# Two tiles in one instruction: the splits into high and low parts, and two of the sums, in the 1024x1024 layers of a decoder layer

**Profiler page.** How to read it: one execution, slowest core, us unless ns; L and a number is a source line. 1 busy time by engine, 2 the same in 40 slices (tenths; PEclk the granted TensorE clock), 3 DMA queues, 4 the chain that set the end, 5 groups by cost and what they waited for, 6 DMA issues and landing times.

```text
span 374.7 us, 5044 instructions
## 1 busy us (share of the span) xinstructions
PE 359.7 (96%) x1772; PEld 299.6 (80%) x1772; DVE 279.1 (74%) x562; ACT 234.3 (63%) x417; POOL 68.7 (18%) x105
## 2 busy tenths in 40 slices
PE   8999997999996999999999999999999999999993
PEld 4888796778785788888888997778888888888892
DVE  3358877789997389776677649977949968666775
ACT  2044465686566596867859327548778677785821
POOL 1302462355042010011001021000011001000023
PEclk9999999999999799999999999999999999999998
DMA  7996881549587648757964412304674965870002
GB/s 237 331 255 244 299 323 62 146 134 172 167 322 216 178 114 266 195 181 225 267 174 132 156 66 76 113 3 132 203 229 137 276 194 154 261 229 2 0 30 90
DMA packets 27903, 65.47 MB, mean 175 GB/s; under 512 B 2209, under 2 KB 2914, under 8 KB 27490
## 3 DMA queue, kind: packets, MB, share of 16 engines
q0 software_dynamic: 17632, 36.70, 36.5%
q1 hardware_dynamic: 9170, 26.81, 20.5%
q10 hardware_dynamic: 1072, 1.59, 1.2%
HBM read 52.51 MB, written 8.39 MB: 163 GB/s over the span
## 4 chain that ended last, share of the span: by engine, by line
PE 85%; DVE 7%; ACT 3%; DMA 2%; issue 2%; SPq 0%; POOLq 0%; POOL 0%; DVEq 0%; ACTq 0%
PE ps L1408 55%; PE ps L1368 11%; PE ps L1429 7%; PE ps L1277 3%; DMA wout<-in_wout 2%; PE ps L1335 2%; PE ps L1290 2%; DVE stats L855 2%; PE ps L1240 1%; PE ps L1236 1%; PE ps L1260 1%; DVE R L1035 1%; ACT R L668 1%; DVE RT L996 1%; PE ps L1299 1%
## 5 line engine op out<-in xcount | busy, mean ns | idle before, releaser
L1408 PE MATMUL ps<-Z_hi,a_blk 128*128 128x512 f32 x448 | 176.3, 394 | 3.3 <-issue 3.3
L1408 PE MATMUL ps<-Z_lo,a_blk 128*128 128x512 f32 x448 | 175.8, 392 | 0.0
L988 DVE TENSOR_TENSOR Z_lo<-R,Z_hi 128x512 fp32r<-128x512 f32 x128 | 81.6, 693 | 49.8 <-ACT Z_hi L646 49.8
L1408 PEld LDWEIGHTS ps<-Z_hi,a_blk 128*128 128x128 f32 x448 | 85.1, 190 | 22.2 <-issue 4.4
L1408 PEld LDWEIGHTS ps<-Z_lo,a_blk 128*128 128x128 f32 x448 | 85.1, 190 | 17.8
L646 ACT CAST Z_hi<-R 128x512 fp32r<-128x512 f32 x128 | 70.3, 620 | 4.7 <-DVE R L1035 4.6
L699 ACT ACTIVATE R<-ps,scales 128x512 f32<-128x512 f32 x48 | 31.1, 686 | 16.6 <-PE ps L1408 16.6
L509 POOL DMA_DIRECT2D a_blk<-weight_sums x16 | 14.1, 881 | 114.5 <-PE ps L1408 114.0
L1035 DVE SCALAR_TENSOR_TENSOR R<-ps,scales,R 128x512 f32<-128x512 f32 x32 | 23.7, 745 | 10.6 <-ACT R L668 10.6
L668 ACT ACTIVATE R<-ps,scales 128x512 f32<-128x512 f32 x32 | 21.9, 688 | 15.0 <-PE ps L1368 14.9
L1429 PE MATMUL ps<-W_out,Z_hi 128*128 128x256 f32 x128 | 30.9, 283 | 0.0
(11 more groups left out here) (116 smaller groups left out, 478.2 us busy)
## 6 DMA issues: line engine op xcount, KB each, us to landing
a_blk<-weight_sums POOLq DMA_DIRECT2D x16, 1024.0 KB, 5.6
a_blk<-in_ffn_w POOLq DMA_DIRECT2D x12, 1024.0 KB, 6.1
w_orig<-in_ffn_w SPq DMA_DIRECT2D x32, 352.0 KB, 3.3
prep<-in_ffn_w POOLq DMA_DIRECT2D x8, 512.0 KB, 8.4
weight_sums<-prep SPq DMA_DIRECT2D x2, 2048.0 KB, 8.7
W<-in_ffn_w POOLq DMA_DIRECT2D x1, 2048.0 KB, 9.0
x2T_kept_rows<-x2T_all SPq DMA_DIRECT2D x4, 512.0 KB, 3.8
xT<-in_x_feat SPq DMA_DIRECT2D x3, 512.0 KB, 10.3
```

The source lines that it names most:

```text
L988: nc.vector.tensor_tensor(Z[z][1][:, k, :], raw[:, k, :], Z[z][0][:, k, :].bitcast(F32), ALU.subtract).then_inc(z_ready[z], 1)
L1408: mm = nc.tensor.matmul(ps[:, banks[m], :], a[:, k, m * P:(m + 1) * P], z[part][:, k, :], start=(FRESH[p] and k == 0 and part == 0), stop= ...
```

**Timings so far.**

| before | |
|---|---|
| time, median of 3 (range) | 373.4 us (373.38 to 373.56) |
| profiled execution: time, span | 376.4 us, 374.7 us |
| mean granted clock of TensorE | 0.988 of full speed |
| TensorE (PE) matmul busy | 359.7 us (96%) |
| VectorE (DVE) busy, instructions | 279.1 us (74%), 562 |
| ScalarE (ACT) busy, instructions | 234.3 us (63%), 417 |
| GpSimd (POOL) busy | 68.7 us (18%) |
| chain that ended last, by engine | PE 85%, DVE 7%, ACT 3%, DMA 2%, issue 2% |
| chain, hidden-layer matmuls (L1408) | 55% |

**Task.**

```python
def _L0_ffn_ref(x, w1_w, w1_s, w2_w, w2_s, h1_w, h1_s, h2_w, h2_s, w3_w, w3_s):
    h = jax.nn.silu(_tlin(x, w1_w, w1_s)) * _tlin(x, w2_w, w2_s)    # 256 -> 1024
    h = jax.nn.gelu(_tlin(h, h1_w, h1_s), approximate=False)        # 1024 -> 1024
    h = jax.nn.gelu(_tlin(h, h2_w, h2_s), approximate=False)        # 1024 -> 1024
    return _tlin(h, w3_w, w3_s)                                     # 1024 -> 256
```

**Modification.**

`hi`, `lo`, and the sums T3 and T4 take two neighbouring tiles in one instruction, 128x1024 in place of 128x512. Each waits for the later of its two inputs and raises its semaphore by two when both tiles are done. This holds everywhere in `hidden`; the gate stage keeps one tile per instruction, and so do the sums T1 and T2. The hunks left out repeat the two loops shown at the end for the other operands.

```diff
 C11, C22, C12, C21 = 0, HALF, 2 * HALF, 3 * HALF
 Z_SLOTS = 4
 A_SLOTS = 3
+PAIR = 2
...
-            def hi(s, u, raw, k):
+            def hi(s, u, raw, k, tiles=1):
                 if k == 0:
                     wait_z_free(act, s, u)
-                nc.scalar.copy(Z[z_of(s, u)][0][:, k, :], raw[:, k, :]).then_inc(z_hi[z_of(s, u)], 1)
-
-            def gated_hi(s, u, raw, k, slot):
-                act.wait_ge(gate_made, GATE_SLOTS * s + slot + 1)
-                hi(s, u, raw, k)
-
-            def summed_hi(layer, t, raw, k):
-                act.wait_ge(t_made[t], HALF * layer + k + 1)
-                hi(layer // 2, STEPS * (layer % 2) + t, raw, k)
-
-            def gelu_hi(layer, block, s, u, raw, k):
-                act.wait_ge(gelu_made, 4 * HALF * layer + block + k + 1)
-                hi(s, u, raw, k)
+                nc.scalar.copy(Z[z_of(s, u)][0][:, k:k + tiles, :], raw[:, k:k + tiles, :]).then_inc(z_hi[z_of(s, u)], tiles)
+
+            def gated_hi(s, u, raw, k, slot, tiles=1):
+                act.wait_ge(gate_made, GATE_SLOTS * s + slot + tiles)
+                hi(s, u, raw, k, tiles)
+
+            def summed_hi(layer, t, raw, k, tiles=1):
+                act.wait_ge(t_made[t], HALF * layer + k + tiles)
+                hi(layer // 2, STEPS * (layer % 2) + t, raw, k, tiles)
+
+            def gelu_hi(layer, block, s, u, raw, k, tiles=1):
+                act.wait_ge(gelu_made, 4 * HALF * layer + block + k + tiles)
+                hi(s, u, raw, k, tiles)
...
-                for k in range(HALF):
-                    summed_hi(layer, T1, R11, k)
+                for k in range(0, HALF, PAIR):
+                    summed_hi(layer, T1, R11, k, PAIR)
...
-            def lo(s, u, raw, k):
-                z = z_of(s, u)
-                dve.wait_ge(z_hi[z], HALF * z_uses(s, u) + k + 1)
-                nc.vector.tensor_tensor(Z[z][1][:, k, :], raw[:, k, :], Z[z][0][:, k, :].bitcast(F32),
-                                        ALU.subtract).then_inc(z_ready[z], 1)
+            def lo(s, u, raw, k, tiles=1):
+                z, ks = z_of(s, u), slice(k, k + tiles)
+                dve.wait_ge(z_hi[z], HALF * z_uses(s, u) + k + tiles)
+                nc.vector.tensor_tensor(Z[z][1][:, ks, :], raw[:, ks, :], Z[z][0][:, ks, :].bitcast(F32),
+                                        ALU.subtract).then_inc(z_ready[z], tiles)
...
             def sum_T3(layer, k):
-                nc.vector.tensor_tensor(R12[:, k, :], R22[:, k, :], R12[:, k, :], ALU.subtract).then_inc(t_made[T3], 1)
+                ks = slice(k, k + PAIR)
+                nc.vector.tensor_tensor(R12[:, ks, :], R22[:, ks, :], R12[:, ks, :], ALU.subtract).then_inc(t_made[T3], PAIR)
 
             def sum_T4(layer, k):
                 s, l = divmod(layer, 2)
-                wait_z_ready(dve, s, STEPS * l + B21, k + 1)
-                dve.wait_ge(t_made[T2], HALF * layer + k + 1)
-                nc.vector.tensor_tensor(R21[:, k, :], R21[:, k, :], RT2[:, k, :], ALU.subtract).then_inc(t_made[T4], 1)
+                ks = slice(k, k + PAIR)
+                wait_z_ready(dve, s, STEPS * l + B21, k + PAIR)
+                dve.wait_ge(t_made[T2], HALF * layer + k + PAIR)
+                nc.vector.tensor_tensor(R21[:, ks, :], R21[:, ks, :], RT2[:, ks, :], ALU.subtract).then_inc(t_made[T4], PAIR)
...
                 look(0)
-                for k in range(HALF):
-                    lo(s, op + T1, R11, k)
-                for k in range(HALF):
+                for k in range(0, HALF, PAIR):
+                    lo(s, op + T1, R11, k, PAIR)
+                for k in range(0, HALF, PAIR):
                     if k == 0:
                         dve.wait_ge(t_made[T1], HALF * (layer + 1))
                     sum_T3(layer, k)
-                for k in range(HALF):
+                for k in range(0, HALF, PAIR):
                     sum_T4(layer, k)
                 look(1)
 
-                for k in range(HALF):
-                    lo(s, op + T3, R12, k)
+                for k in range(0, HALF, PAIR):
+                    lo(s, op + T3, R12, k, PAIR)
                 if layer == 0:
                     second_moments(CHUNKS - 1)
                 look(2)
...
```

More of the change, by code:

```diff
@@ L716, in hidden @@
                 if l:
-                    for k in range(HALF):
-                        gelu_hi(layer - 1, C21, s, op + B21, R21, k)
+                    for k in range(0, HALF, PAIR):
+                        gelu_hi(layer - 1, C21, s, op + B21, R21, k, PAIR)
                 round_looks(0)
@@ L735, in hidden @@
                     nc.scalar.copy(U2[:, m, :], ps[:, X[m], :]).then_inc(u2_made, 1)
-                for k in range(HALF):
-                    summed_hi(layer, T3, R12, k)
+                for k in range(0, HALF, PAIR):
+                    summed_hi(layer, T3, R12, k, PAIR)
                 if layer == 0:
@@ L743, in hidden @@
                     gelu_bank(C11, m, 2, Y[m], R11, T1)
-                for k in range(HALF):
+                for k in range(0, HALF, PAIR):
                     if l:
-                        gelu_hi(layer - 1, C22, s, op + B22, R22, k)
+                        gelu_hi(layer - 1, C22, s, op + B22, R22, k, PAIR)
                     else:
-                        gated_hi(s, op + B22, R22, k, 3 * HALF + k)
+                        gated_hi(s, op + B22, R22, k, 3 * HALF + k, PAIR)
                 round_looks(3)
@@ L755, in hidden @@
                     nc.scalar.copy(R22[:, m, :], ps[:, Y[m], :]).then_inc(p5_copied, 1)
-                for k in range(HALF):
-                    summed_hi(layer, T4, R21, k)
-                for k in range(HALF):
-                    gelu_hi(layer, C11, s, C11_OUT if l else STEPS + B11, R11, k)
+                for k in range(0, HALF, PAIR):
+                    summed_hi(layer, T4, R21, k, PAIR)
+                for k in range(0, HALF, PAIR):
+                    gelu_hi(layer, C11, s, C11_OUT if l else STEPS + B11, R11, k, PAIR)
                 if layer == 0:
@@ L771, in hidden @@
                 if l:
[L772 to L775, removed]
-                else:
-                    for k in range(HALF):
-                        summed_hi(layer + 1, T2, RT2, k)
+                    for k in range(0, HALF, PAIR):
+                        gelu_hi(layer, C22, s, C22_OUT, R22, k, PAIR)
+                    for k in range(0, HALF, PAIR):
+                        gelu_hi(layer, C12, s, C12_OUT, R12, k, PAIR)
+                else:
+                    for k in range(0, HALF, PAIR):
+                        summed_hi(layer + 1, T2, RT2, k, PAIR)
                 round_looks(6)
@@ L1089, in hidden @@
                 if l:
-                    for k in range(HALF):
-                        lo(s, op + B21, R21, k)
+                    for k in range(0, HALF, PAIR):
+                        lo(s, op + B21, R21, k, PAIR)
                 if layer == 0:
@@ L1112, in hidden @@
                 look(2)
-                for k in range(HALF):
-                    lo(s, op + B22, R22, k)
+                for k in range(0, HALF, PAIR):
+                    lo(s, op + B22, R22, k, PAIR)
                 look(3)
-                for k in range(HALF):
-                    lo(s, op + T4, R21, k)
+                for k in range(0, HALF, PAIR):
+                    lo(s, op + T4, R21, k, PAIR)
                 for m in range(HALF - 1):
@@ L1124, in hidden @@
                 c22_and_u4(HALF - 1)
-                for k in range(HALF):
-                    lo(s, C11_OUT if l else STEPS + B11, R11, k)
+                for k in range(0, HALF, PAIR):
+                    lo(s, C11_OUT if l else STEPS + B11, R11, k, PAIR)
                 look(5)
@@ L1132, in hidden @@
                 if l:
[L1133 to L1136, removed]
+                    for k in range(0, HALF, PAIR):
+                        lo(s, C22_OUT, R22, k, PAIR)
+                    for k in range(0, HALF, PAIR):
+                        lo(s, C12_OUT, R12, k, PAIR)
                 else:
@@ L1141, in hidden @@
                         sum_T2(layer + 1, k)
-                    for k in range(HALF):
-                        lo(s, STEPS + T2, RT2, k)
+                    for k in range(0, HALF, PAIR):
+                        lo(s, STEPS + T2, RT2, k, PAIR)
                 look(6)
```

**Outcome.** About level: a run takes 0.47% more time than it did.

The changed kernel took 376.78 us (375.81 to 377.98, 17 executions) against 375.08 us of the kernel before (373.31 to 376.76, 17 executions that include the three first shown). The ratio is 1.0047, 95% interval 1.0026 to 1.0068: slower by 1.7 us. My forecast was 373.3 us and no change.

The account below looks back on a forecast made before the run. TensorE was taken to set the time in the hidden layers. The sum was 373.4 + 0 - at most 0.3 us of small waits = 373.3 us, with 372.7 to 374.1 us holding it 8 times in 10.

Parts of the forecast that it names:

- The splits are not what TensorE waits for: Hidden layers: TensorE sets the time; VectorE idled 49.8 us before its subtractions for ScalarE's copies, so splits wait for others.
- no new wait: Hidden layers: an operand's first tile is ready up to 1.3 us later, but most operands are split one to two steps ahead.
- 52 instructions fewer on ScalarE and 68 on VectorE: Hidden layers: the change removes these instructions, so both engines shed some microseconds, none of it on the path.
- The sum as written: Whole kernel: 373.4 + 0 - at most 0.3 us of small waits = 373.3 us.
- The strongest way to a loss that I named: Coarser hand-over puts a tile's delay, 0.6 us, on the path in each of four layers: 375.8 us; slower by over 0.2%: 0.11.
- the one gap of TensorE: First hidden-layer pass: 3.27 us until the first gelu ends, held by a weight comparison's late DMA; predicted to stay.
- nothing ahead of that load is touched: Before the weight comparison's DMA in the hidden layers: the edit changes nothing, so the gap and slow matmuls stay.
- this term: Change in TensorE's one gap and the slow matmuls behind it, in the hidden layers: 0 us.

**Why the prediction was wrong.**

**What it had right.** I forecast 373.3 us, no change. The splits are not what TensorE waits for, and working on two tiles at a time puts no new wait into the steps of the hidden layers. Shown by moving one weight comparison away from the first gelu, which takes the one gap out: the kernel took 370.26 us before the change and 370.13 us with it. ScalarE and VectorE shed 4.4 and 4.7 us of work off the path. I had counted 52 instructions fewer on ScalarE and 68 on VectorE; it is 56 and 72, since I left out the splits of one sum (T2), which read another buffer. The sum as written, 373.4 us less at most 0.3 us, gives 373.1 to 373.4 us, of which I took 373.3. The strongest way to a loss that I named, a tile's delay in each layer for 375.8 us, was not the one that happened.

**The step that failed.** I found the one gap of TensorE, 3.27 us in front of the fourth step of the first hidden layer, traced it to a DMA load that a weight comparison waits for, and then wrote that nothing ahead of that load is touched, so the gap and the slow matmuls behind it stay. In the sum this term stood at 0; it came to 1.0 us of gap and, by the estimate below, 0.8 us of slower matmuls. I had followed semaphores only. The instructions changed on VectorE run beside GpSimd's work, and GpSimd issues a transfer that shares the DMA engines with that load.

**The main cause.** VectorE's subtractions of 128x1024, 1.2 us each and back to back, hold GpSimd's operations longer than those of 128x512 did. GpSimd computed the factors of a layer norm in four small operations that took 2.9 us from start to end before and 4.4 us after; the 1 MB weight block issued behind them left at 112.47 us in place of 111.00 us; the comparison's load, issued near 114 us, landed 5.2 us after its issue in place of 4.0 us; the first gelu and TensorE followed, with a gap of 4.30 us in place of 3.27 us. Shown both ways: with only four double instructions there (eight of 128x512 joined) the kernel before took 377.02 us against 375.15 us without them, with a gap of 4.35 us, all of the loss; with only those four taken apart again the changed kernel took 375.29 us with a gap of 3.09 us, a ratio of 1.0001 to the kernel before. And with the weight comparison moved behind the first gelu, GpSimd was held just as long, and the change cost nothing (370.13 against 370.26 us).

The Trainium skill has the first link. SBUF — State Buffer, "SBUF: two separate sides", says of the port pair that VectorE and GpSimd share that "whichever [...] starts first gets the pair for the whole instruction", and counts VectorE operations with two SBUF inputs among those that take it, against a GpSimd operation that reads SBUF. The traces agree: 0.48 us for the first small operation beside instructions of 0.6 us, 1.02 us beside those of 1.2 us, 0.2 us beside an idle VectorE. They show that GpSimd is held; that it is this port is the page's word. The sentence does not cover the longest hold: with the block issued ahead of the small operations the first of them took 5.33 us, as long as the whole row of double instructions took to end.

**The second link, the DMA.** In every trace the load landed 0.8 to 0.9 us behind the block, whenever either had been issued:

| run | block issued | block landed | load issued | load landed | gap |
|---|---|---|---|---|---|
| changed, block ahead of the small operations | 110.55 us | 6.0 us later | 113.83 us | 3.5 us later | 5.45 us (the norm on ScalarE came late) |
| changed, the four double instructions taken apart | 110.83 us | 6.1 us later | 113.93 us | 3.8 us later | 3.09 us |
| before | 111.00 us | 6.3 us later | 114.14 us | 4.0 us later | 3.27 us |
| changed | 112.47 us | 5.7 us later | 113.83 us | 5.2 us later | 4.30 us |
| before, with the four double instructions | 113.17 us | 5.8 us later | 114.57 us | 5.2 us later | 4.35 us |

The block's landing comes from the same table of DMA issues, before and after:

```profile
a_blk<-weight_sums POOLq DMA_DIRECT2D x1, 1024.0 KB, 6.3
...
a_blk<-weight_sums POOLq DMA_DIRECT2D x1, 1024.0 KB, 5.7
```

So the load's landing follows the block's issue, and the double instructions do not slow the block on its way: it needs 5.7 us with them and 6.3 us without. The first row has all the double instructions and the shortest load, so they do not delay the load in another way either. The traffic of the two queues shows the same. The load's queue moved 0.32 MB in the microsecond from 116 us before and in that from 117 us after, each time as the block's queue ran dry (0.09 MB). Why the load comes out behind the block and does not share evenly with it, no run here shows.

**The size: how 1.0 us of gap became 1.7 us of time.** The rest is TensorE's clock behind the gap. In the 2.78 us after the gap of the changed kernel the windows (length, busy time and count by engine, then granted clock, DMA share and GB/s) show half clock, 1.2 GHz, and then 2.4 GHz:

```profile
121.92:124.70 2.78, 2.78 (x7) 2.20 (x8) 0.11 (x1) 2.78 (x5) 0.00 (x0) 0.50 1.14 339
124.70:203.36 78.66, 78.66 (x349) 65.17 (x348) 57.74 (x79) 58.89 (x84) 8.06 (x10) 1.00 0.67 195
```

In the second pass a matmul takes 101.79/448 = 0.227 us, so the 352 behind the gap would take 80.0 us at full clock; they took 81.44 us here, a loss of 1.4 us, and 82.79 us in the profiled execution of the kernel before, a loss of 2.8 us. The other traces lie at and between these: 1.4 us with the four double instructions alone (gap 4.35 us), 1.7 us with the four taken apart (gap 3.09 us), 2.4 us with the block issued first (gap 5.45 us). The loss thus does not follow the length of the gap, and is not the same from trace to trace.

The sum with it, from the kernels without a gap: before, 370.26 + 3.27 = 373.5 us without a slow stretch, which is the shortest seen (373.31 us), and 376.3 us with the long one; after, 370.13 + 4.30 + 1.4 = 375.8 us, the traced execution and the shortest seen (375.81 us), and 377.2 us with a long one.

The kernel before thus sometimes passes its gap with no clock loss; of 17 executions of the changed kernel none did. The mean granted clock of each execution bears this out, though no trace of a short one was taken: it is 0.995 or 0.996 in three executions of the kernel before at 373.5 to 373.8 us, as in the kernels without a gap (0.994 to 0.998), and 0.987 to 0.993 in its longer ones; in the changed kernel it never passes 0.992. If the gap has its traced length in every execution, the medians leave 375.08 - 373.5 = 1.6 us of clock before and 376.78 - 374.4 = 2.4 us after. Of the 1.7 us, 1.0 is then the gap and 0.8 the clock, less the 0.1 us by which the changed kernel is shorter with the gap taken out. The split between gap and clock is an estimate; the 1.7 us is measured. Why the longer gap costs more clock in the median stays open.

The Trainium skill, TensorE: Matmul & The Clock Gate, Part 1, has a gate that lets half of the clock through after idleness, and says that how much runs at that half varies from run to run. The traces agree with two levels, 0.50 and 1.00, and with losses of 1.4 to 2.8 us behind the gap.

**The range.** I set 372.7 to 374.1 us around three executions within 0.2 us of each other, although the profiled execution of the same kernel stood at 376.4 us beside them and had the slow matmuls in its rows. The kernel before alone covers 373.31 to 376.76 us, and the three I had seen were among its six short ones (373.3 to 373.6 us) of 17. Even a right call of no change would have missed the measured time by more than 1 us.

**What to carry to other kernels.**

A longer VectorE instruction on two tensors in SBUF is not free for a GpSimd that does small work beside it: look at what GpSimd computes or issues in the same stretch, and whether something that the bottleneck waits for lies behind it or shares the DMA engines with it. Where the profile shows one gap on the bottleneck, take its whole neighbourhood as open to change, engines and transfers without a semaphore to the edit included; here that gap was also the thing to mend, since moving one weight comparison by a step brought 375.04 to 370.26 us. And where a gap is followed by a slow clock, expect the time of one and the same kernel to spread by as much as that stretch costs, here up to 2.8 us, and do not take three executions close together for its spread.

**What was not expected of the hardware.**

- A GpSimd operation on 128x4 elements took 0.2 us beside an idle VectorE, 0.48 us beside instructions of 0.6 us, 1.02 us beside those of 1.2 us, and 5.33 us in one trace, where it waited for a back-to-back row of them to end. In the other traces with double instructions three such operations got done within such a row; what makes the difference is not shown.
- A block of 1 MB issued 1.5 us later lengthened another queue's load of 352 KB by 1.2 us (4.0 to 5.2 us): the load, issued 1.4 to 3.3 us behind the block, landed 0.8 to 0.9 us behind it in all five traces that have the gap.
- What the stretch at half clock behind the gap costs does not follow the gap: 1.4 us behind gaps of 4.30 and 4.35 us, 1.7 us behind 3.09 us, 2.4 us behind 5.45 us, 2.8 us behind 3.27 us. With the gap of 3.09 us TensorE even ran its first 1.0 us at full clock (1.00) before the granted clock fell to 0.50.
